# VectorE adds epsilon to the layer norm's variance, and GpSimd keeps only the power

## The chip, the cores and the metric

One Trainium2 chip, eight cores. The program runs on all eight, each with one batch row of the input; nothing is exchanged between them. The metric is the device time of the slowest core in microseconds (us).

## The reference

The input x is 8 rows of 512 tokens with 128 channels. Four residual blocks follow each other, each over a layer norm without gain or bias:

```python
x = x + attn_a(_layernorm(x))      # linear attention, 16 heads, and a 3-tap convolution
x = x + ffn(_layernorm(x))         # 8 experts, top 2, hidden 256
x = x + attn_b(_layernorm(x))      # spiking block, with two layer norms of its own
x = x + ffn(_layernorm(x))         # the same experts again
def _layernorm(x, axis=-1, eps=1e-05):
    m = jnp.mean(x, axis=axis, keepdims=True)
    v = jnp.var(x, axis=axis, keepdims=True)
    return (x - m) / jnp.sqrt(v + eps)
```

attn_b computes three products R, K, V, runs each through a leaky integrate-and-fire recurrence over the tokens (a step halves, adds and resets at a threshold), multiplies by an output matrix, norms (ln1), goes through a hidden layer of 512 with the same recurrence twice, and norms again (ln2). So there are six norms in all. This change touches how `1 / sqrt(v + eps)` is made in each of them.

## The kernel before

Tokens lie on the 128 partitions, so one batch row is four tiles of 128 tokens by 128 channels. Behind the attention, the work is cut into two halves A and B of two tiles each. A mixture of experts over one half is a unit: A1 and B1 are the first, A2 and B2 the second. The five engines have a program each, written out by hand in order, and semaphores tie them together; nothing is scheduled by a tool.

A unit runs over the eight experts. TensorE makes the two up products of a chunk (`up`, lines 313 to 315, the first ones of a unit 412 to 416), ScalarE takes silu (L715), VectorE multiplies the two (`gate_product`, L1167, tile `hidden`), and TensorE goes on with the chunk after next only when that product is there (`gated`). The down products follow (L434). In A1 and B2 VectorE sums the experts up (L1187), in B1 and A2 ScalarE scales them (L744) and TensorE sums (L457).

The spiking recurrence is guessed in short segments and then checked. `segments` yields a chain of small VectorE instructions (L1238 and L1248), each waiting for the one before. `meanwhile()` puts the next step of the chain that is in `running` between other instructions, and `go_on` advances a chain by hand. TensorE fills its pauses with products that nobody reads (`keep_warm`, L325).

A layer norm is spread over two engines:

- `stats` on VectorE (L1029 to L1038): statistics of each tile (L1031), a step of a chain if one runs, a wait, then the aggregation of each tile into mean and variance `mv` (L1036), which raises `has_var`.
- `rstd` on GpSimd (L871 to L877): it waits for `has_var`, adds epsilon (L874), waits for itself, and raises to the power -0.5 (L876), which raises `has_rstd`.
- the user on VectorE: `normalise` (L1043) waits for `has_rstd`. In ln_g it is `g_stats`, which waits for `has_var` itself (L1381) before it scales (L1383), and `x3_stats` (L1392) for `has_rstd`.

There are eleven calls of `stats` and of `rstd`: ln_x once over four tiles, and ln_res0, ln_z, ln_a, ln_g and ln_res1 once for each half over two tiles. GpSimd's other work is memsets, the low parts of some expert weights (L881), a split of weights, sums with a bias (L887, L990), and waits for the checks of the recurrence. The order of VectorE's stages is the list from L1399 on. Around ln_res0 it is residual(A), norm_in(A1), residual(B), split_in(A1) (tile `x_lo`), lo_experts(3) (tile `experts_lo`, L1056), then the first gate product of A1. ln_z A stands between the last weighing of A1 and the first gate product of B1, with `z_norm(A)` behind two gate products. ln_z B stands before the end of the first chain and `rkv_check(A)`, inside which `z_norm(B)` runs.

Of the kernel before, what the change touches and what calls it, by code (L numbers as in the profile page):

```python
# [26 lines left out]
def build_program(nc, dram):  # L27
# [5 lines left out]
    ALU = mybir.AluOpType  # L33
# [5 lines left out]
    P = 128  # L39
    TILES = N // P  # L40
    GROUPS, _, PER_GROUP, UP = dram["experts"].shape
    E = GROUPS * PER_GROUP
    HID = UP // 2
# [5 lines left out]
    LN_EPS, ATT_EPS = 1e-5, 1e-6  # L49
# [16 lines left out]
    with ctx:  # L66
# [194 lines left out]
        def nothing(*_):  # L261
            pass
# [588 lines left out]
        def _(pool):  # L851
            st = Steps(pool, s.pool_steps)
            g = nc.gpsimd
# [17 lines left out]
            def rstd(ln, tiles, n=0):  # L871
                part_of = slice(tiles[0], tiles[-1] + 1)
                pool.wait_ge(ln.has_var[n], 1)
                st.did(g.tensor_scalar(ln.var[:, part_of], ln.mv[:, part_of, 1], LN_EPS, None, ALU.add))  # L874
                st.settle()
                g.tensor_tensor(ln.rstd[:, part_of], ln.var[:, part_of], minus_half[:, part_of], ALU.pow)\  # L876
                    .then_inc(ln.has_rstd[n], 1)  # L877

            def lo_experts(n):
                pool.wait_ge(s.experts_hi_done, n + 1)  # L880
                g.tensor_tensor(experts_lo[:, group(n)], experts_f[:, group(n)], experts_hi[:, group(n)].bitcast(fp32),  # L881
                                ALU.subtract).then_inc(s.pool_lo_done, 1)

            rstd(ln_x, ALL)
            pool.wait_ge(s.rows_loaded, 16)
            for j in ALL:
# [7 lines left out]
            for h in (A, B):  # L894
                rstd(ln_res[0], tiles_of(h), h)
# [92 lines left out]
            def x2_with_bias(h):  # L988
                for j in tiles_of(h):
                    last = g.tensor_tensor(x2_plus_b[:, j], moe_out[0][:, j], ln2_b, ALU.add)  # L990
                last.then_inc(of_half[h].x2b_done, 1)

            rstd(ln_z, tiles_of(A), A)
            rstd(ln_z, tiles_of(B), B)
            prove_in_front(A)
# [14 lines left out]
        def _(dve):  # L1010
            st = Steps(dve, s.dve_steps)
            chains = [Steps(dve, to.chain) for to in of_half]
            v = nc.vector
            running = []

            def go_on(chain, steps=None):

                while steps is None or steps > 0:
                    if next(chain, StopIteration) is StopIteration:
                        return False  # L1020
                    steps = None if steps is None else steps - 1
                return True

            def meanwhile(steps=1):

                for chain in running:
                    go_on(chain, steps)

            def stats(ln, src, tiles, n=0):  # L1029
                for j in tiles:  # L1030
                    ins = v.bn_stats(ln.stats[:, j], src(j))  # L1031
                st.did(ins)
                meanwhile()
                st.settle()
                for j in tiles:
                    ins = v.bn_aggr(ln.mv[:, j], ln.stats[:, j])  # L1036
                ins.then_inc(ln.has_var[n], 1)
                meanwhile()  # L1038

            def normalise(ln, dst, src, tiles, done, n=0):  # L1040
                dve.wait_ge(ln.has_rstd[n], 1)
                for j in tiles:
                    ins = v.tensor_scalar(dst(j), src(j), ln.mv[:, j, 0:1], ln.rstd[:, j:j + 1],  # L1043
                                          ALU.subtract, ALU.mult)
                ins.then_inc(done, 1)
# [13 lines left out]
            def attention():  # L1059
                dve.wait_ge(s.x_loaded, 16)  # L1060
                stats(ln_x, lambda j: x_tok[:, j], ALL)
                dve.wait_ge(s.consts_loaded, 16)
                v.tensor_scalar(centre[:], ident, 1.0 / C, None, ALU.subtract).then_inc(s.centre_done, 1)
# [49 lines left out]
            def residual(h, bank):  # L1113
                dve.wait_ge(of_half[h].proj_ps, 1)
                dve.wait_ge(s.xb_done, 1)
                st.did(v.tensor_tensor(flat(part(res[0], h)), bank[:, 0:HN], flat(part(x_plus_b, h)), ALU.add))
                st.settle()
                stats(ln_res[0], lambda j: res[0][:, j], tiles_of(h), h)
# [191 lines left out]
            def z_stats(h):  # L1310
                dve.wait_ge(s.weighed, (h + 1) * E)
                stats(ln_z, lambda j: moe_out[0][:, j], tiles_of(h), h)
# [200 lines left out]
```

## Time and profile before

| what | value |
|---|---|
| median of 3 runs (lowest to highest) | 190.35 us (190.22 to 190.37) |
| the profiled execution's own time | 190.37 us |
| its span, slowest of 8 cores (all: 186.9 to 188.6) | 188.6 us |
| TensorE busy | 158.7 us, 84% |
| VectorE busy | 151.4 us, 80% |
| ScalarE busy | 65.5 us, 35% |
| GpSimd busy | 27.7 us, 15% |
| mean granted clock of TensorE, by core | 0.943 to 0.964 of full speed |

The time is longer than the span by what lies around the first and the last instruction. Busy shares are averages over stages with different limits; which engine ends a stage is read from the chain of waits and from the timeline of that stage. All rows below are of core 3, the slowest.

### The profile page before, as it was taken

The page shows a single profiled execution, that of the slowest core. Times are in us where ns is not written, and L with a number is a line of the kernel's source. Part 1 is how long each engine was busy: PE and PEld are TensorE (multiplying, and loading weights), DVE is VectorE, ACT ScalarE, POOL GpSimd, SP SyncE. Part 2 cuts the span into 40 slices and gives each one's busy share as a digit, 9 for nine tenths or more (in the row PEclk, how much of TensorE's full clock was granted, in tenths as well). Part 3 has the DMA queues.
Part 4 walks back from the last instruction along what each step waited for, and adds up shares of the span by engine and source line. Part 5 has one row for each costly group of instructions (what it writes and reads, how often), then busy time and mean ns, then how long its engine had stood idle before and what let it go on. Part 6 is the DMA issues. An engine that isn't in the chain of part 4 may idle for free.

```text
span 188.6 us, 3252 instructions; the slowest of 8 cores (186.9 to 188.6 us)
## 1 busy us (share of the span) xinstructions
PE 158.7 (84%) x1037; PEld 122.6 (65%) x1037; DVE 151.4 (80%) x632; ACT 65.5 (35%) x182; POOL 27.7 (15%) x58
## 2 busy tenths in 40 slices
PE   7999979999899999776029883599689999999994
PEld 2666749999799995433003451334379987899993
DVE  1596977766779998998999989999997896637663
ACT  4168325232555441406100026200135542453330
POOL 4244750530200002030000110001100001200000
PEclk9999999999999999999856998559999999999999
DMA  5999100000000000000000000000000000000000
GB/s 95 196 355 327 48 0 2 0 5 0 0 3 2 0 0 3 0 3 0 0 0 0 2 3 0 0 0 0 0 2 5 0 0 5 0 28 3 2 0 28
DMA packets 2818, 5.27 MB, mean 28 GB/s; under 512 B 368, under 2 KB 1648, under 8 KB 2672
## 3 DMA queue, kind: packets, MB, share of 16 engines
q1 hardware_dynamic: 2800, 5.06, 9.7%
q8 instruction: 8, 0.13, 0.3%
q14 instruction: 10, 0.08, 0.1%
HBM read 4.80 MB, written 0.26 MB: 27 GB/s over the span
## 4 chain that ended last, share of the span: by engine, by line
PE 48%; DVE 42%; issue 4%; ACT 2%; POOL 2%; POOLq 0%; DVEq 0%
PE down_bank L434 13%; DVE seg_v L1248 8%; DVE warm_u L1238 5%; PE up_a L313 3%; PE up_b L313 3%; PE up_b L314 3%; PE up_b L315 3%; PE up_a L314 3%; PE up_a L315 3%; PE side L457 3%; PE down_bank L325 2%; DVE experts_lo L1056 2%; DVE experts_f L1238 2%; DVE rkv_u L1274 2%; DVE hidden L1167 2%
## 5 line engine op out<-in xcount | busy, mean ns | idle before, releaser
L325 PE MATMUL down_bank<-warmer 128*128 128x512 bf16 x128 | 36.8, 435 | 11.2 <-DVE rkv_u L1238 9.9
L434 PE MATMUL down_bank<-down_w,hidden 128*128 128x128 f32 x240 | 32.1, 277 | 0.7 <-DVE hidden L1167 0.4
L325 PEld LDWEIGHTS down_bank<-warmer 128*128 128x128 bf16 x128 | 13.3, 108 | 27.9 <-DVE rkv_u L1238 10.3
L434 PEld LDWEIGHTS down_bank<-down_w,hidden 128*128 128x128 f32 x240 | 29.4, 191 | 1.3 <-issue 1.1
L1248 DVE SCALAR_TENSOR_TENSOR seg_v<-warm_u 128x64 f32<-128x64 f32 (+2 forms) x106 | 21.0, 214 | 0.9
L715 ACT ACTIVATE silu<-up_a 128x256 f32<-128x256 f32 x32 | 12.3, 385 | 24.0 <-PE up_a L315 19.1
L313 PE MATMUL up_a<-x_hi,experts_lo 128*128 128x256 f32 x56 | 18.8, 336 | 1.1 <-DVE hidden L1167 1.1
L313 PE MATMUL up_b<-x_hi,experts_lo 128*128 128x256 f32 x64 | 18.4, 288 | 0.0
L315 PE MATMUL up_b<-x_lo,experts_hi 128*128 128x256 f32 x64 | 18.0, 281 | 0.0
L314 PE MATMUL up_b<-x_hi,experts_hi 128*128 128x256 f32 x64 | 18.0, 281 | 0.0
L1167 DVE TENSOR_TENSOR hidden<-silu,up_a 128x256 f32<-128x256 f32 x32 | 13.3, 417 | 4.8 <-ACT silu L715 4.7
L1167 DVE TENSOR_TENSOR hidden<-silu,up_b 128x256 f32<-128x256 f32 x32 | 13.4, 418 | 4.4 <-ACT silu L715 4.4
L314 PE MATMUL up_a<-x_hi,experts_hi 128*128 128x256 f32 x56 | 15.7, 281 | 0.0
L315 PE MATMUL up_a<-x_lo,experts_hi 128*128 128x256 f32 x56 | 15.7, 281 | 0.0
L715 ACT ACTIVATE silu<-up_b 128x256 f32<-128x256 f32 x32 | 12.3, 384 | 9.3 <-PE up_b L315 8.5
L744 ACT ACTIVATE weighted<-down_bank,comb 128x128 f32<-128x128 f32 x30 | 9.4, 364 | 12.0 <-PE down_bank L434 12.0
L313 PEld LDWEIGHTS up_b<-x_hi,experts_lo 128*128 128x128 f32 x64 | 12.1, 189 | 0.3 <-DVE hidden L1167 0.2
L314 PEld LDWEIGHTS up_b<-x_hi,experts_hi 128*128 128x128 f32 x64 | 12.1, 189 | 0.0
L315 PEld LDWEIGHTS up_b<-x_lo,experts_hi 128*128 128x128 f32 x64 | 12.0, 188 | 0.0
L313 PEld LDWEIGHTS up_a<-x_hi,experts_lo 128*128 128x128 f32 x56 | 10.6, 189 | 2.1 <-DVE hidden L1167 1.4
L1238 DVE SCALAR_TENSOR_TENSOR warm_u<-seg_v,f_steps 128x64 f32<-128x64 f32 x50 | 11.1, 222 | 0.5
L1238 DVE SCALAR_TENSOR_TENSOR warm_u<-seg_v,rkv_in 128x32 f32<-128x32 f32 (+2 forms) x51 | 11.1, 245 | 0.3
(235 smaller groups left out, 300.5 us busy)
## 6 DMA issues: line engine op xcount, KB each, us to landing
experts_f<-in_experts SPq DMA_DIRECT2D x4, 512.0 KB, 10.0
down_w<-in_down SPq DMA_DIRECT2D x1, 1024.0 KB, 11.3
x_tok<-in_x SPq DMA_DIRECT2D x1, 256.0 KB, 3.1
attn_w<-in_attn_w SPq DMA_DIRECT2D x1, 256.0 KB, 5.0
rkvo_w<-in_rkvo SPq DMA_DIRECT2D x1, 256.0 KB, 10.7
lif_w<-in_lif_w SPq DMA_DIRECT2D x1, 256.0 KB, 10.9
lif_f<-in_lif_w SPq DMA_DIRECT2D x1, 256.0 KB, 11.4
out_x<-moe_out SPq DMA_DIRECT2D x2, 128.0 KB, 1.9
```

Of the source, the lines that this page charges most:

```text
L313: mm(out, w_lo, m_hi, start=True, stop=False)
L314: mm(out, w_hi, m_hi, start=False, stop=False)
L315: return mm(out, w_hi, m_lo, start=False, stop=True)
L325: mm(bank[:], warmer[:, 0:P], warmer[:], start=True, stop=True)
L434: last = mm(down_bank[:, at * C:(at + 1) * C], hidden[:, e % 2, c, j * P:(j + 1) * P], down_w[:, e, c], start=(c == 0), stop=(c == CHUNKS ...
L457: mm(where, ident, flat(weighted[:, e % 2]), start=False, stop=(e == weighed_aside(u) - 1))\
L715: activation(silu[:, c, span(u.half)], up_banks[c][0][:, 0:HN], ACT.Silu).then_inc(s.silu_done, 1)
L744: last = activation(weighted[:, e % 2, at], down_bank[:, at * C:(at + 1) * C], ACT.Copy, scale=comb[:, j, e:e + 1])
L1056: v.tensor_tensor(experts_lo[:, group(n)], experts_f[:, group(n)], experts_hi[:, group(n)].bitcast(fp32), ALU.subtract).then_inc(s.dve_lo_ ...
L1167: v.tensor_tensor(hidden[:, e % 2, c, span(u.half)], silu[:, c, span(u.half)], up_banks[c][1][:, 0:HN], ALU.mult).then_inc(s.gated, 1)
L1238: done[n] = chain.did(v.scalar_tensor_tensor(u_i, seg_v[h][:, c:d, 0:count], HALF, x_i, ALU.mult, ALU.add))
L1248: done[n] = chain.did(v.scalar_tensor_tensor(seg_v[h][:, c:d, 0:count], u_i, V_TH, u_i, ALU.is_lt, ALU.mult))
```

## The change

Each call of `stats` gets a VectorE instruction more and each call of `rstd` a GpSimd instruction and a wait less. `has_var` is raised by VectorE's addition in place of the aggregation. VectorE waits for its own aggregation before the addition; the step of a running chain, if any, stands between the aggregation and that wait.

```diff
@@ -871,8 +871,6 @@
             def rstd(ln, tiles, n=0):
                 part_of = slice(tiles[0], tiles[-1] + 1)
                 pool.wait_ge(ln.has_var[n], 1)
-                st.did(g.tensor_scalar(ln.var[:, part_of], ln.mv[:, part_of, 1], LN_EPS, None, ALU.add))
-                st.settle()
                 g.tensor_tensor(ln.rstd[:, part_of], ln.var[:, part_of], minus_half[:, part_of], ALU.pow)\
                     .then_inc(ln.has_rstd[n], 1)
 
@@ -1034,8 +1032,11 @@
                 st.settle()
                 for j in tiles:
                     ins = v.bn_aggr(ln.mv[:, j], ln.stats[:, j])
-                ins.then_inc(ln.has_var[n], 1)
+                st.did(ins)
                 meanwhile()
+                st.settle()
+                part_of = slice(tiles[0], tiles[-1] + 1)
+                v.tensor_scalar(ln.var[:, part_of], ln.mv[:, part_of, 1], LN_EPS, None, ALU.add).then_inc(ln.has_var[n], 1)
```

## Rows read from the trace of the kernel before

**Rows 1.** The page: the chain that ended last, and one costly group.

```profile
PE 48%; DVE 42%; issue 4%; ACT 2%; POOL 2%; POOLq 0%; DVEq 0%
...
L1248 DVE SCALAR_TENSOR_TENSOR seg_v<-warm_u 128x64 f32<-128x64 f32 (+2 forms) x106 | 21.0, 214 | 0.9
```

**Rows 2.** Timeline, two small VectorE instructions (start, duration, what [idle before, releaser]).

```profile
51.24 0.16 DVE L1140 TENSOR_TENSOR lead<-best 128x2 f32<-128x2 f32 x1
51.32 0.08 DVE L1144 MATCH_VALUE_LOAD best_no<-best,scores 128x8 f32 x1
```

**Rows 3.** Timeline around ln_res0, halves A and B.

```profile
23.22 0.25 DVE L1036 BATCH_NORM_AGGREGATE ln_res_mv<-ln_res_stats 128x2 f32<-128x6 f32 x2
23.56 0.22 POOL L874 TENSOR_SCALAR ln_res_var<-ln_res_mv 128x2 f32<-128x2 f32 x1 [1.17 <-DVE ln_res_mv L1036]
23.87 0.72 POOL L876 TENSOR_TENSOR ln_res_rstd<-ln_res_var,minus_half 128x2 f32<-128x2 f32 x1
24.62 0.60 DVE L1043 TENSOR_SCALAR resn<-res,ln_res_mv,ln_res_rstd 128x128 f32<-128x128 f32 x2 [1.15 <-POOL ln_res_rstd L876]
...
26.28 0.39 DVE L1129 TENSOR_TENSOR x_lo<-side,x_hi 128x256 fp32r<-128x256 f32 x1
...
26.59 1.22 DVE L1056 TENSOR_TENSOR experts_lo<-experts_f,experts_hi 128x1024 fp32r<-128x1024 f32 x1
...
26.75 1.62 POOL L876 TENSOR_TENSOR ln_res_rstd<-ln_res_var,minus_half 128x2 f32<-128x2 f32 x1
...
27.72 0.41 DVE L1167 TENSOR_TENSOR hidden<-silu,up_a 128x256 f32<-128x256 f32 x1
```

**Rows 4.** Timeline around ln_z A, at the start of unit B1.

```profile
47.85 0.25 DVE L1036 BATCH_NORM_AGGREGATE ln_z_mv<-ln_z_stats 128x2 f32<-128x6 f32 x2
...
48.02 0.39 DVE L1167 TENSOR_TENSOR hidden<-silu,up_a 128x256 f32<-128x256 f32 x1
...
48.46 0.39 PE L313 MATMUL up_a<-x_hi,experts_lo 128*128 128x256 f32 x1 [0.27 <-DVE hidden L1167]
```

**Rows 5.** Timeline around ln_z B.

```profile
74.05 0.37 DVE L1248 SCALAR_TENSOR_TENSOR seg_v<-rkv_u 128x32 f32<-128x32 f32 x2
...
76.03 0.44 PE L319 MATMUL side<-consts,xn 128*128 128x128 f32 x2 [0.54 <-DVE xn L1043]
```

**Rows 6.** Timeline around ln_a A and the chain behind it.

```profile
83.01 0.17 DVE L1248 SCALAR_TENSOR_TENSOR seg_v<-warm_u 128x48 f32<-128x48 f32 x1
...
83.22 0.24 DVE L1238 SCALAR_TENSOR_TENSOR warm_u<-seg_v,rkv_in 128x48 f32<-128x48 f32 x1
83.48 0.72 POOL L876 TENSOR_TENSOR ln_a_rstd<-ln_a_var,minus_half 128x2 f32<-128x2 f32 x1
...
84.05 0.21 DVE L1248 SCALAR_TENSOR_TENSOR seg_v<-warm_u 128x48 f32<-128x48 f32 x1
84.23 0.73 DVE L1043 TENSOR_SCALAR k_tok<-side,ln_a_mv,ln_a_rstd 128x128 f32<-128x128 f32 x2
...
88.65 0.20 DVE L1242 COPY warm_u<-f_steps 128x64 f32<-128x64 f32 x1 [0.19 <-ACT f_steps L808]
```

**Rows 7.** Timeline, the norm of ln_a B.

```profile
109.72 0.73 DVE L1043 TENSOR_SCALAR k_tok<-side,ln_a_mv,ln_a_rstd 128x128 f32<-128x128 f32 x2 [0.22 <-POOL ln_a_rstd L876]
```

**Rows 8.** Timeline, VectorE in ln_g A and ln_res1 A.

```profile
130.38 0.61 DVE L1383 SCALAR_TENSOR_TENSOR x_tok<-side,ln_g_mv,rows 128x128 f32<-128x128 f32 x2
...
131.48 0.61 DVE L1392 SCALAR_TENSOR_TENSOR res<-x_tok,ln_g_rstd,x_plus_b 128x128 f32<-128x128 f32 x2
...
134.04 0.60 DVE L1043 TENSOR_SCALAR resn<-res,ln_res_mv,ln_res_rstd 128x128 f32<-128x128 f32 x2
```

**Rows 9.** Timeline, TensorE and VectorE in ln_g B and ln_res1 B.

```profile
160.39 0.19 PEld L313 LDWEIGHTS up_a<-x_hi,experts_lo 128*128 128x128 f32 x1 [0.25 <-DVE hidden L1167]
...
163.14 0.60 DVE L1043 TENSOR_SCALAR resn<-res,ln_res_mv,ln_res_rstd 128x128 f32<-128x128 f32 x2 [0.50 <-POOL ln_res_rstd L876]
...
163.79 0.44 PE L319 MATMUL side<-consts,resn 128*128 128x128 f32 x2 [0.40 <-DVE resn L1043]
```

## The prediction

> **What bounds the kernel now.** I read the chain of waits first: it is 48% TensorE and 42% VectorE and only 2% GpSimd [rows 1]. So the end is set by VectorE and TensorE taking turns, and GpSimd counts only in the short stretches where one of them stands still for a reciprocal root. Then I read the GpSimd lines of the norm, and after that the timeline around each of the eleven norm calls (ln_x once; ln_res0, ln_z, ln_a, ln_g and ln_res1 once for each half). For each call the reader should ask two things: what does VectorE do right behind the aggregation, and who takes the root, and was it late?
>
> **What moves, and its price.** Eleven GpSimd additions go, with the wait between each and its power. Today the sequence, at ln_res0 A, is: the aggregation ends at 23.22 + 0.25 = 23.47; the GpSimd addition starts at 23.56 (0.09 for the crossing); the power starts at 23.87 (0.31 later) and takes 0.72; the consumer starts at 24.62, 0.03 behind it [rows 3]. In the new order VectorE waits for its own aggregation, adds, and GpSimd crosses over once, with the power.
>
> No VectorE addition of two columns is in the trace. The nearest row is a two-column subtraction that waits for its own engine: it starts 0.03 behind the end of what it reads, lasts 0.16, and the next independent instruction starts 0.08 behind its start [rows 2]. I take these. For the duration I keep as ends 0.08, the instruction right after it [rows 2], and 0.22, what the same addition takes on GpSimd [rows 3]. Less than nothing is excluded, because VectorE loses no instruction.
>
> Two numbers follow:
> - The power starts 0.03 + 0.16 + 0.09 = 0.28 behind the aggregation's end, against 0.09 + 0.31 = 0.40 now. The root comes 0.12 sooner where VectorE has nothing in between.
> - VectorE's next instruction used to start 0.08 behind the start of the last aggregation, overlapping it. Now it waits for that aggregation (0.16), 0.03, and the addition's slot (0.08): 0.27 instead of 0.08, so **0.19 later**. Where one step of a spike chain (meanwhile) already stands between, the addition falls into the gap in which the next step waits for that one, and costs nearly nothing.
>
> **The eleven calls, one by one.** The sum is made against the profiled execution's own 190.37 (span 188.6 and 1.8 around it); the median of the runs shown is 190.35, so nothing changes in going over to it.
>
> 1. ln_x: VectorE's next real work is a copy that waits for TensorE, and the root is there well before xn, which stands behind two such copies. The addition lies in that cover: 0. Without the cover it would be 0.19.
> 2. ln_res0 A and B, one path. The root of A was waited for, so resn comes 0.12 sooner. Behind it VectorE does half B's residual, statistics and aggregation, then x_lo at 26.28, then experts_lo at 26.59, then the first gate product at 27.72, with no idle time [rows 3]. The addition of B stands in that row: +0.19. Net +0.07, and x_hi, being ready earlier, is not late next. GpSimd's power for B starts earlier too, but its user comes in a gap behind two gate products: 0. I take **+0.06** (rounding of the starts).
> 3. ln_z A: the aggregation starts at 47.85, the first gate product of B1 at 48.02, and TensorE's next expert starts at 48.46 after idling for that product [rows 4]. VectorE's row shows no idle time, so silu was not late. The gate product moves 0.19, TensorE moves with it, and the chain then stays on TensorE to the end of B1. Queued behind the waiting addition are both gate products. The root itself has slack. **+0.19**.
> 4. ln_z B: behind the aggregation the spike chain's end starts at once (74.05), then the rescan and z_norm, without a gap, and TensorE idled 0.54 for z_norm's output at 76.03 [rows 5]. The root comes early and is not waited for. **+0.19**.
> 5. ln_a A: a chain step starts at 83.01 and the next at 83.22 [rows 6]. The aggregation ends at 83.09, so the addition starts at 83.12 and the next step need not move. k_tok began at 84.23, 0.03 behind the power (83.48 + 0.72). The power could be 0.11 sooner, but k_tok can't start before 0.13 behind the chain step at 84.05 [rows 6], at 84.18. That helps what follows: the filling by ScalarE is what VectorE idled for at 88.65 [rows 6]. **-0.05**.
> 6. ln_a B: VectorE stood idle 0.22 for the root before k_tok at 109.72 [rows 7]. The addition is held 0.02 or 0.03 by the chain step before it, so the root is 0.09 sooner, and k_tok with it; the chain's last steps stand behind k_tok. **-0.09**.
> 7. ln_g A, then ln_res1 A. g_scaled waits for has_var, which now stands for the addition: it starts 0.04 behind the aggregation's end at 130.38 today [rows 8]. Then it starts behind the chain step (130.39), the addition (0.16) and 0.04, at 130.59: 0.20 later. The residual at 131.48 was waiting for the root (0.04 behind it); now VectorE's own two chain steps are late next and it starts at 131.62, 0.14 later. In ln_res1 the chain step covers the addition and the power is 0.09 sooner; resn at 134.04 was bound by the root [rows 8]. 0.14 - 0.09 gives 0.05, and the chain steps, late by 0.09 to 0.14, are just as near. **+0.07**. TensorE waits for resn to start A2.
> 8. ln_g B, then ln_res1 B. The same wait on has_var puts g_scaled and the gate product behind it 0.19 later, and TensorE's weight load waited 0.25 for that product before 160.39 [rows 9]. The later residual and statistics inherit it. Then the root was waited for (0.50 idle before resn at 163.14) and comes 0.11 to 0.12 sooner: 0.19 - 0.11 [rows 9]. The 0.19 on TensorE's expert disappears in TensorE's own wait for resn (0.40, at 163.79). **+0.08**.
>
> Sum: 0.06 + 0.19 + 0.19 - 0.05 - 0.09 + 0.07 + 0.08 = **+0.45 us**. 190.37 + 0.45 = 190.82, by the median 190.80. The VectorE duration enters at items 2, 3, 4, 7 and 8, more weakly where only the slot counts. With 0.08 for 0.16 the sum falls by up to 0.4, to 190.4; with 0.22 it rises by up to 0.3, to 191.1.
>
> **Where a rule and a row part.** At ln_res0 B the power today starts 0.16 behind the start of experts_lo (26.75 against 26.59) and takes 1.62, where the one at 23.87, of the same shape, takes 0.72 [rows 3]: VectorE's subtraction with two inputs from memory kept GpSimd out. Now the power would start some 0.13 before experts_lo. The trace shows what a power that is first does: the chain step at 84.05, which has two such inputs too, ran wholly inside the power that began at 83.48 and took 0.21, no more than the mean of its line, 214 ns over 106 of them [rows 1, 6]. So I charge nothing. The Trainium skill (SBUF — State Buffer, section "SBUF: two separate sides") says that of two such instructions the one that starts first has the shared ports for all of its duration and the other blocks fully. This case's trace agrees for experts_lo first; for the power first, the step at 84.05 speaks against it; by the page's rule the time would be that of the first rival below.
>
> **The rivals.**
> - *The power holds the ports* (slower still). experts_lo would wait until the power ends: 0.72 - 0.13 = 0.59 more before the first gate product, which TensorE waits for. 190.8 + 0.6 = 191.4. For it: the 1.62. Against it: the step at 84.05. It decides once the power is issued before experts_lo. Chance 0.10.
> - *A TensorE stage makes good what it lost* (no change to be seen). If one of the two 0.19 of ln_z is taken up by another wait in B1 or in rkv_check, the sum is 0.26, 190.6. Against it: neither stretch shows idle time behind the site on the engine that leads. For it: the chain changes engines often, and each wait that is only just last hides some hundredths. Chance 0.24.
> - *The shorter root wins* (faster). If VectorE's additions slip into its latency gaps at all places, as behind the chain steps, only the roots count: 0.12 at ln_res0 A, 0.05 and 0.09 at ln_a, 0.09 at ln_res1 A, 0.11 at ln_res1 B, -0.46: 189.9. For it the wait for the aggregation would have to cost nothing. The point of decision is the start of the first gate product of B1: if it stays 0.08 behind the last aggregation's start, this is the case. Against it: the overlap seen today at 48.02 [rows 4] is exactly what the wait ends. Chance 0.08.
> - The forecast has 0.58.
>
> **From cases to numbers.** A measurement of this kernel can tell about 0.2% (0.4 us) from no change. The forecast's 0.45 lies just beyond that, with three quarters and more of its cases above: 0.46 slower, 0.12 same. The port rival is 0.10 slower; the second is 0.22 same and 0.02 slower; the third 0.06 faster and 0.02 same. Together 0.06 faster, 0.36 same, 0.58 slower. The range, 190.4 to 191.3, holds both ends of the addition's price and the second rival, and leaves out the third and most of the first.
>
> **What would show it.** Right: a two-column VectorE addition of about 0.16, 0.03 behind each aggregation; the power 0.28 behind the aggregation's end; the gate product at 48.02 and the chain step at 74.05 about 0.19 later against their aggregations; g_scaled 0.2 behind where it was; k_tok of half B earlier. Wrong: an addition of 0.08 or 0.25, an experts_lo of over 1.8 us behind ln_res0 B, or a gate product that still overlaps the aggregation. If the power took longer now that it waits for another engine, the exposed roots would give nothing back and the sum would be near 0.8.

## The result: slower by 0.7 us, and the profile after

The changed kernel took 191.20 us (median of 20 runs, 190.61 to 192.38 but for one at 204.21), the kernel before 190.38 beside it (20 runs, 190.10 to 191.65). The ratio is 1.0038, 95% interval 1.0020 to 1.0057, so +0.72 us (0.38 to 1.09). Run again beside another set, it took 190.73 against 190.14, ratio 1.0034 (1.0021 to 1.0047), +0.65. Ratios and their intervals leave out single executions that a disturbance lengthened; medians are of all runs. The forecast was 190.8, +0.45, from 190.4 to 191.3: the right side, inside the range, and some 0.2 to 0.3 short.

The profiled execution took 190.71; its longest core had a span of 188.9. The page's line of busy times, and its chain that ended last:

```profile
PE 157.7 (83%) x1037; PEld 123.0 (65%) x1037; DVE 152.6 (81%) x643; ACT 65.5 (35%) x182; POOL 24.8 (13%) x47
...
PE 54%; DVE 37%; issue 3%; ACT 3%; POOL 1%; DVEq 0%; POOLq 0%
```

The eleven additions have moved: VectorE has 643 instructions, GpSimd 47, which were 632 and 58. VectorE is busy for 1.2 us more (151.4 before), GpSimd for 2.9 less (27.7 before). GpSimd's share of the chain falls from 2% to 1% [rows 1]. Neither total says what the time did. That is read at the sites.

The timeline of the changed kernel, core 6, around the ten calls behind ln_x (start us, duration us, then what, and in brackets the idle time before it and who ended it). Its lines behind the norm stand 1 higher than before's; the aggregation is L1034, the addition L1039, the power L874:

```profile
22.62 0.25 DVE L1034 BATCH_NORM_AGGREGATE ln_res_mv<-ln_res_stats 128x2 f32<-128x6 f32 x2
22.91 0.17 DVE L1039 TENSOR_SCALAR ln_res_var<-ln_res_mv 128x2 f32<-128x2 f32 x1
23.15 0.72 POOL L874 TENSOR_TENSOR ln_res_rstd<-ln_res_var,minus_half 128x2 f32<-128x2 f32 x1 [1.36 <-DVE ln_res_var L1039]
23.91 0.60 DVE L1044 TENSOR_SCALAR resn<-res,ln_res_mv,ln_res_rstd 128x128 f32<-128x128 f32 x2 [0.83 <-POOL ln_res_rstd L874]
...
25.93 0.70 POOL L874 TENSOR_TENSOR ln_res_rstd<-ln_res_var,minus_half 128x2 f32<-128x2 f32 x1 [2.06 <-DVE ln_res_var L1039]
26.09 1.22 DVE L1057 TENSOR_TENSOR experts_lo<-experts_f,experts_hi 128x1024 fp32r<-128x1024 f32 x1
...
47.34 0.25 DVE L1034 BATCH_NORM_AGGREGATE ln_z_mv<-ln_z_stats 128x2 f32<-128x6 f32 x2
47.62 0.17 DVE L1039 TENSOR_SCALAR ln_z_var<-ln_z_mv 128x2 f32<-128x2 f32 x1
47.70 0.42 DVE L1168 TENSOR_TENSOR hidden<-silu,up_a 128x256 f32<-128x256 f32 x1
48.18 0.39 PE L313 MATMUL up_a<-x_hi,experts_lo 128*128 128x256 f32 x1 [0.50 <-DVE hidden L1168]
...
73.60 0.25 DVE L1034 BATCH_NORM_AGGREGATE ln_z_mv<-ln_z_stats 128x2 f32<-128x6 f32 x2
73.88 0.17 DVE L1039 TENSOR_SCALAR ln_z_var<-ln_z_mv 128x2 f32<-128x2 f32 x1
73.96 0.40 DVE L1249 SCALAR_TENSOR_TENSOR seg_v<-rkv_u 128x32 f32<-128x32 f32 x2
75.97 0.44 PE L319 MATMUL side<-consts,xn 128*128 128x128 f32 x2 [0.77 <-DVE xn L1044]
...
82.98 0.17 DVE L1249 SCALAR_TENSOR_TENSOR seg_v<-warm_u 128x48 f32<-128x48 f32 x1
83.10 0.17 DVE L1039 TENSOR_SCALAR ln_a_var<-ln_a_mv 128x2 f32<-128x2 f32 x1
83.19 0.24 DVE L1239 SCALAR_TENSOR_TENSOR warm_u<-seg_v,rkv_in 128x48 f32<-128x48 f32 x1
83.35 0.71 POOL L874 TENSOR_TENSOR ln_a_rstd<-ln_a_var,minus_half 128x2 f32<-128x2 f32 x1 [1.15 <-DVE ln_a_var L1039]
83.99 0.21 DVE L1249 SCALAR_TENSOR_TENSOR seg_v<-warm_u 128x48 f32<-128x48 f32 x1
84.11 0.72 DVE L1044 TENSOR_SCALAR k_tok<-side,ln_a_mv,ln_a_rstd 128x128 f32<-128x128 f32 x2
...
129.96 0.19 DVE L1239 SCALAR_TENSOR_TENSOR warm_u<-seg_v,f_steps 128x64 f32<-128x64 f32 x1
130.07 0.17 DVE L1039 TENSOR_SCALAR ln_g_var<-ln_g_mv 128x2 f32<-128x2 f32 x1
130.28 0.61 DVE L1384 SCALAR_TENSOR_TENSOR x_tok<-side,ln_g_mv,rows 128x128 f32<-128x128 f32 x2
...
162.74 0.70 POOL L874 TENSOR_TENSOR ln_res_rstd<-ln_res_var,minus_half 128x2 f32<-128x2 f32 x1 [2.27 <-DVE ln_res_var L1039]
163.47 0.60 DVE L1044 TENSOR_SCALAR resn<-res,ln_res_mv,ln_res_rstd 128x128 f32<-128x128 f32 x2 [0.15 <-POOL ln_res_rstd L874]
```

The two profiled cores began their work at different times, so only distances within one trace compare, and there are two to read at each site.

- **From the aggregation to the power.** At ln_res0 A the pair of aggregations starts at 22.62 and ends at 22.87, the addition starts 0.04 behind that, and the power 0.28 behind it; before, the power was 0.40 behind it [rows 3].
- **From the aggregation to VectorE's own next instruction.** At ln_z A the gate product now stands 0.36 behind the start of the aggregations, where it stood 0.17 behind [rows 4]. TensorE's idle time before the next expert grew from 0.27 to 0.50. At ln_z B the end of the chain stands 0.36 behind it (73.60 and 73.96), where before the step at 74.05 [rows 5] stood 0.16 behind aggregations that start at 73.89, and TensorE's wait for xn grew from 0.54 to 0.77. The aggregations at ln_z B in the kernel before, core 3:

```profile
73.89 0.25 DVE L1036 BATCH_NORM_AGGREGATE ln_z_mv<-ln_z_stats 128x2 f32<-128x6 f32 x2
```

One core of each kernel can mislead, so I took the same distances on all eight. The kernel's stages are cut at VectorE's instructions; each length is the mean of 8 cores. The cores agree within 0.03 us in all rows but two: the second, in the kernel before, and the one with two lengths.

| stage (VectorE, start to start) | before | after | difference | forecast |
|---|---|---|---|---|
| residual A to resn A1 | 2.370 | 2.252 | -0.118 | |
| resn A1 to first gate product of A1 | 3.126 | 3.325 | +0.199 | item 2 in all: +0.06, came +0.08 |
| statistics of ln_z A to first gate product of B1 | 0.688 | 0.883 | +0.195 | item 3: +0.19 |
| from there to statistics of ln_z B | 25.350 | 25.383 | +0.033 | 0 |
| statistics of ln_z B to xn B | 2.015 | 2.237 | +0.222 | item 4: +0.19 |
| statistics of ln_a A to k_tok A | 1.935 | 1.839 | -0.096 | item 5: -0.05 |
| statistics of ln_a B to k_tok B | 1.914 | 1.797 | -0.117 | item 6: -0.09 |
| statistics of ln_g A to resn A2 | 4.473 | 4.536 | +0.063 | item 7: +0.07 |
| resn A2 to statistics of ln_g B | 24.41 or 24.90 | 24.41 or 24.90 | see below | 0 |
| statistics of ln_g B to resn B2 | 4.683 | 4.755 | +0.072 | item 8: +0.08 |

The rows add up to +0.45: +0.08 + 0.195 + 0.033 + 0.222 - 0.096 - 0.117 + 0.063 + 0.072. The stages between them, not shown, differ by less than 0.02, but for the one from k_tok B to the statistics of ln_g A: there one core of the changed kernel is 0.34 longer than the others, which makes +0.04 in the mean. So the sum of the sites came as forecast, and the measured time holds 0.2 to 0.3 more than the sites. The stage from resn A2 on has two lengths, and a core has one or the other: 1 of 8 cores had the long one before, 2 of 8 after.

In the second row two cores of the kernel before needed 3.22 and the other six 3.10, while in the changed kernel all need 3.32 to 3.35. The two are also the cores with the shortest spans (186.9 and 187.0). On the six that can set the time the row grew by 0.22 and the first one shrank by 0.11, so item 2 came to +0.11 there, and the sum to +0.48.

### The profile page after: what moved, and what is told of

It reads as the page before. It is cut to its first block, busy times and chain, and to the rows that moved or that the text cites. A ratio compares the mean times of both kernels' runs of the same rounds, so it can differ in the third digit from the quotient of the medians.

```text
span 188.9 us, 3252 instructions; the slowest of 8 cores (187.0 to 188.9 us)
## 1 busy us (share of the span) xinstructions
PE 157.7 (83%) x1037; PEld 123.0 (65%) x1037; DVE 152.6 (81%) x643; ACT 65.5 (35%) x182; POOL 24.8 (13%) x47
## 4 chain that ended last, share of the span: by engine, by line
PE 54%; DVE 37%; issue 3%; ACT 3%; POOL 1%; DVEq 0%; POOLq 0%
PE down_bank L434 14%; DVE seg_v L1249 8%; DVE warm_u L1239 5%; PE down_bank L325 4%; PE up_a L313 4%; PE up_b L313 4%; PE up_b L314 4%; PE up_b L315 4%; PE up_a L314 3%; PE up_a L315 3%; PE side L457 3%; DVE experts_lo L1057 2%; DVE rkv_u L1275 2%; PE side L319 2%; DVE experts_f L1239 2%
## 5 line engine op out<-in xcount | busy, mean ns | idle before, releaser
L325 PE MATMUL down_bank<-warmer 128*128 128x512 bf16 x128 | 36.3, 430 | 11.2 <-DVE rkv_u L1239 9.9
L1188 DVE SCALAR_TENSOR_TENSOR acc<-down_bank,comb,acc 128x128 f32<-128x128 f32 x24 | 7.3, 346 | 5.0 <-PE down_bank L434 5.0
```

Source lines behind the costliest of these rows:

```text
L325: mm(bank[:], warmer[:, 0:P], warmer[:], start=True, stop=True)
L1188: ins = v.scalar_tensor_tensor(target[:, j], bank[:, 0:C], comb[:, j, e:e + 1], source[:, j], ALU.mult, ALU.add)
```

## The experiments

The experiments put the addition on VectorE for some of the norms alone. They share this edit of the changed kernel, in which only the test differs:

```diff
+        def on_vector(ln, n):
+            return ln is ln_z
...
                 pool.wait_ge(ln.has_var[n], 1)
+                if not on_vector(ln, n):
+                    st.did(g.tensor_scalar(ln.var[:, part_of], ln.mv[:, part_of, 1], LN_EPS, None, ALU.add))
+                    st.settle()
...
+                if on_vector(ln, n):
                     st.did(ins)
                     meanwhile()
                     st.settle()
...
+                else:
+                    ins.then_inc(ln.has_var[n], 1)
+                    meanwhile()
```

**1. ln_z alone** (`return ln is ln_z`, as above).

> Only the two calls of ln_z have VectorE's addition; the other nine are as before. Theory of the forecast (the wait for the aggregation and the addition's slot stand in VectorE's row, nothing gives them back): from the statistics of ln_z A to the first gate product of B1 0.88 us in place of 0.69, from the statistics of ln_z B to z_norm of B 2.23 in place of 2.02, every other stage as before, total +0.4 us, 190.8. Rival (a later wait takes the loss up): the two stages grow the same, but B1 or the stretch behind z_norm shrinks by some 0.2, total +0.2 or less. Rival (the additions are free and the slower median of the changed kernel comes from the stages up to the first norm): total within 0.1 of before.

It took 191.09 us (6 runs) against 190.39, ratio 1.0042 (1.0029 to 1.0055), +0.80. The two sites came as in the changed kernel: the gate product +0.194, xn B +0.224, all others as before. That is +0.42 to 0.45, and the time lost nearly twice that. The rest was in a place that the edit does not touch. Core 2, in A2:

```profile
136.91 0.23 DVE L1259 SCALAR_TENSOR_TENSOR seg_v<-experts_f 128x64 f32<-128x64 f32 x1
137.35 0.42 DVE L1178 TENSOR_TENSOR hidden<-silu,up_b 128x256 f32<-128x256 f32 x1 [0.21 <-PE up_a L318]
```

The same two in the kernel before, core 1:

```profile
136.62 0.22 DVE L1248 SCALAR_TENSOR_TENSOR seg_v<-experts_f 128x64 f32<-128x64 f32 x1
136.76 0.41 DVE L1167 TENSOR_TENSOR hidden<-silu,up_b 128x256 f32<-128x256 f32 x1
```

From step to gate product it is 0.44 instead of 0.14, on all 8 cores. The product's inputs had been there for long, and the releaser named in the brackets is only the last to be done by the profile. With it the stage is 24.70 on five cores where it was 24.41, and 24.9 to 25.1 on the other three. So +0.45 at the sites and +0.29 here, 0.74 against 0.80 measured.

**2. Only where the root was waited for or a chain step covers the addition** (ln_res0 A, ln_a, ln_res1).

```diff
-            return ln is ln_z
+            return ln is ln_a or ln is ln_res[1] or (ln is ln_res[0] and n == 0)
```

> VectorE's addition only where its user waits for the root and the addition has cover: ln_res0 half A, both of ln_a, both of ln_res1. ln_x, ln_res0 half B, ln_z and ln_g are as before. Theory of the forecast: residual A to norm A1 2.25 in place of 2.37, ln_a A 1.84 in place of 1.94, ln_a B 1.80 in place of 1.91, ln_res1 A 0.05 sooner, ln_res1 B 0.11 sooner, and no stage longer: -0.5 us, 189.9, faster than both kernels. Rival (TensorE or a filling by ScalarE is late next everywhere): each gain is gone one stage later, total within 0.1 of before. Rival (a VectorE addition costs about 0.2 wherever it stands): +0.5, 190.9.

It took 189.82 us (median of 12 runs) against 190.39, ratio 0.9977 (0.9960 to 0.9994). The sites gave -0.125 at ln_res0 A, 0 at ln_res0 B and ln_z, -0.096 and -0.118 at ln_a, -0.078 and -0.132 at ln_g with ln_res1: -0.55. This is faster than both kernels, so it was run once more:

> VectorE's addition only at ln_res0 A, ln_a and ln_res1, a second time, beside the next kernel. Theory: stages as in its first run, 0.55 us less than before in all, total 0.4 to 0.6 less than before. Rival (its first result was the chip's or the moment's): total within 0.2 of before.

189.86 us (12 runs, 189.31 to 190.22) against 190.47, ratio 0.9957 (0.9935 to 0.9979). The differences of the two medians, 0.57 and 0.61, are what the sites add up to. The shorter root is worth somewhat more than it was priced at (0.46), and the whole loss of the change lies in the other calls: ln_res0 B, ln_z and ln_g.

**3. The wait alone.** The kernel before, with its GpSimd addition, and with a VectorE wait for its own aggregation at ln_z.

```diff
                 ins.then_inc(ln.has_var[n], 1)
                 meanwhile()
+                if ln is ln_z:
+                    dve.wait_ge(ln.has_var[n], 1)
```

> The kernel before, with one wait more at each ln_z: VectorE waits for its own aggregation before it goes on; the addition stays on GpSimd. Theory of the forecast (0.19 is 0.11 of waiting for the aggregation and 0.08 of the addition's slot): from the statistics of ln_z A to the first gate product 0.80 us, between the 0.69 of the kernel before and the 0.88 of the changed one; from the statistics of ln_z B to z_norm of B 2.13, between 2.02 and 2.24. Rival (the addition alone is the price): 0.69 and 2.02, as before. Rival (the wait alone is the price): 0.88 and 2.24.

A single run, 191.07 us (against 190.14), whose time tells little; the stages are what it was for. Statistics to gate product: 0.802, between 0.688 without anything and 0.883 with the addition. Statistics to xn B: 2.172, between 2.015 and 2.237. Core 0, at ln_z A:

```profile
46.85 0.25 DVE L1040 BATCH_NORM_AGGREGATE ln_z_mv<-ln_z_stats 128x2 f32<-128x6 f32 x2
47.13 0.42 DVE L1180 TENSOR_TENSOR hidden<-silu,up_a 128x256 f32<-128x256 f32 x1
```

The product stands 0.28 behind the start of the pair and no longer overlaps it. So of the +0.195 at A, 0.114 is the wait and 0.081 the addition's slot; of the +0.222 at B, 0.157 and 0.065. The first chain step at B moved by 0.118 with the wait alone, as much as the product at A; the other 0.04 came between it and xn. Most of the price is not the addition but that VectorE must let its aggregation finish.

**4. ln_x back on GpSimd** (`return ln is not ln_x`).

> The changed kernel with ln_x as before (GpSimd adds there). Theory of the forecast (ln_x costs nothing, its addition lies under the wait for TensorE): the same as the changed kernel in every stage behind the first norm, total 0.4 over before, and no difference in the stages before it beyond that between cores. Rival (the later centre matrix on VectorE holds TensorE's second product up): the stretch from the arrival of x to the first norm is 0.1 to 0.2 shorter than in the changed kernel, and the runs near 192.3 us that the changed kernel had are gone.

190.84 us (11 runs) against 190.39, ratio 1.0033 (1.0016 to 1.0049). Behind the first norm no stage of the table but the one with two lengths differs from the changed kernel by more than 0.01. Ahead of it the cores differ from each other by about 1 us, so that a tenth can't be told there by the stages. The timelines of the changed kernel tell a little more: the addition delays the `centre` matrix by 0.20 on all eight cores, but the copy behind it still finds VectorE idle, waiting for TensorE, for 0.20 to 0.76 on six; on the other two, where TensorE's product came early, it follows without a pause. So item 1 is 0 on most cores, and not under cover on all.

**5. g_scaled without its wait.** In the changed kernel has_var stands for the addition, but g_scaled reads the mean alone, which the aggregation has left. Its wait can go: VectorE has itself waited for the aggregation, ahead of the addition.

```diff
-                dve.wait_ge(ln_g.has_var[h], 1)
```

> The changed kernel without the wait of ln_g's scaling for has_var; the aggregation has been waited for just before, so mean and variance are there. Theory of the forecast (the loss in ln_g is the wait for the addition's end, the addition itself takes a slot of 0.07): the scaling starts 0.07 to 0.1 behind the addition's start in place of 0.2; from the statistics of ln_g A to the norm of A2 4.43 to 4.48 in place of 4.54, from those of ln_g B to the norm of B2 4.66 in place of 4.76; total 0.15 to 0.2 less than the changed kernel. Rival (the addition occupies VectorE for its whole 0.17): both stages stay within 0.03 of the changed kernel.

190.54 us (10 runs) against 190.39, ratio 1.0006 (0.9993 to 1.0020). ln_g A to resn A2 fell to 4.396, from 4.536, and ln_g B to resn B2 to 4.621, from 4.755: -0.27 against the changed kernel, where 0.15 to 0.20 was expected. (Experiment 4, the changed kernel but for ln_x, took 190.84 beside it.) Core 0:

```profile
129.78 0.17 DVE L1039 TENSOR_SCALAR ln_g_var<-ln_g_mv 128x2 f32<-128x2 f32 x1
129.86 0.60 DVE L1383 SCALAR_TENSOR_TENSOR x_tok<-side,ln_g_mv,rows 128x128 f32<-128x128 f32 x2
```

The scaling starts 0.08 behind the addition's start instead of 0.21. What hurt at ln_g was that a reader of the mean waited for an instruction that makes the variance. Half A is then faster than before the change (4.473), since the root is sooner.

**6. The changed kernel again**, for its size and its stages.

> The changed kernel unchanged, a second time. Theory: every stage behind the first norm repeats to 0.02 us, total 0.4 to 0.6 over before. Stages that come in two lengths (the first expert products of A2, 24.41 or 24.90 on a core; the stretch before the first norm) differ again from core to core. Rival (the changed kernel causes the runs near 192.3 us, in which one core starts late): again about one run in four lies there; if not, they are rare in every kernel.

190.73 us (5 runs) against 190.14, ratio 1.0034 (1.0021 to 1.0047). Every stage of the table came within 0.01 of the first time, but for the one with two lengths, where 1 core of 8 was long instead of 2. Five of the first 20 times lay at 192.3, none of these five; one of 11 of experiment 4 and one of 6 of experiment 1 did too. In that last one (192.59) the profile has one core at 190.8, whose work began late with its load of consts; and beside the last set of runs five of 29 times of the kernel before lay at 191.6 to 191.9. So I don't count these to the change, though they are 5 of the changed kernel's 25 times and 6 of 88 of the kernel before (with 191.65 of its first 20), which does not rule out that the change has a part in them. Without the five and the 204.21 the median of the first 20 is 191.0, 0.6 over the kernel before, as in the second set.

**7. The place of the stall.** Experiment 1 with 16 one-column memsets on VectorE at the very start, while it waits for x. If the 0.29 in A2 belongs to what runs there, it stays; if it belongs to the position in VectorE's program, it moves.

```diff
+                for n in range(16):
+                    v.memset(pad[:, n:n + 1], 0.0)
                 dve.wait_ge(s.x_loaded, 16)
```

> The kernel with VectorE's addition at ln_z alone, and 16 one-column VectorE memsets ahead of its wait for x, where VectorE stands idle for over 3 us. In that kernel a gate product of A2 started 0.29 us late on all eight cores with all its inputs there, a loss that neither the kernel before nor the changed one has. Theory (the stall hangs on where the instruction lies in VectorE's program): the 0.29 at that gate product is gone, the stage from the norm of A2 to the statistics of ln_g B is 24.41 (24.90 on some cores) in place of 24.70; total about 0.3 less, 190.8. Rival (the stall comes from the addition at ln_z by way of the timing of another engine): it stays at 24.70.

190.83 us (4 runs) against 190.14, ratio 1.0040 (1.0025 to 1.0054): no gain. But the stage in A2 fell to 24.37 on all cores, and B2 grew, 22.82 where it was 22.57; A1 and B1 were each 0.1 shorter than in experiment 1. Core 2:

```profile
138.00 0.22 DVE L1262 SCALAR_TENSOR_TENSOR seg_v<-experts_f 128x64 f32<-128x64 f32 x1
138.15 0.41 DVE L1181 TENSOR_TENSOR hidden<-silu,up_b 128x256 f32<-128x256 f32 x1
...
170.98 0.26 DVE L1170 TENSOR_TENSOR pick<-pick,top_w 128x16 f32<-128x16 f32 x2 [0.44 <-DVE pick L1164]
```

The gate product is back at 0.15 behind its step, and a small operation in B2 now stands idle for 0.44 for what its own engine had done long before. The stall went with the position, not with the work.

The traces hold a clue to what it is. Counting VectorE's recorded instructions with their waits, the stalled one is number 572 in experiment 1 and number 700 here, 128 apart, and in experiment 1 numbers 188 and 700 start late as well (0.30 and 0.35, both made good a little further on). Behind the start of each of these, on all eight cores, DMA queue 14 moves one packet of 8 KB, of the kind "instruction": 0.64 to 0.94 us behind, on most cores 0.65 to 0.67. Windows around that packet, first experiment 1, core 2 (the product at 137.35), then this kernel, core 2 (the operation at 170.98), then the kernel before, core 1; the last number is GB/s, and 8 KB in 0.1 us are 82:

```profile
138.00:138.10 0.10, 0.10 (x2) 0.10 (x3) 0.10 (x1) 0.00 (x0) 0.00 (x0) 1.00 0.35 82
...
171.60:171.70 0.10, 0.07 (x1) 0.00 (x0) 0.10 (x1) 0.10 (x1) 0.00 (x0) 1.00 0.25 82
...
137.70:137.80 0.10, 0.10 (x3) 0.10 (x2) 0.10 (x2) 0.00 (x0) 0.00 (x0) 1.00 0.25 82
```

In the kernel before the packet comes 0.68 behind the chain step at 137.09, the instruction next to the gate product at 136.76: one place further on, where the product's own 0.41 covers the time. So the stall goes with the loading of VectorE's program in blocks, and two instructions more move the edge of a block from a covered place to an exposed one. That the loading causes it is read from these coincidences; no run forced it.

**8. The two lengths of A2.** In cores with the long form TensorE's first expert products behind the norm run slowly. Windows of the kernel before, core 7, one with the long form (stretch in us; busy time and instructions of PE, PEld, DVE, ACT, POOL; granted clock; DMA share; GB/s):

```profile
134.00:136.00 2.00, 2.00 (x10) 1.49 (x11) 1.79 (x8) 0.38 (x1) 0.00 (x0) 0.75 0.00 0
136.00:138.00 2.00, 2.00 (x11) 2.00 (x11) 1.77 (x8) 0.77 (x2) 0.00 (x0) 0.50 0.00 0
138.00:140.00 2.00, 2.00 (x17) 1.97 (x16) 1.85 (x9) 0.77 (x2) 0.00 (x0) 0.90 0.01 4
```

The granted clock is 0.50 in 136 to 138, the lower level of 1.2 GHz, and 0.90 behind it; the products stand 0.21 apart there against 0.12. To see whether TensorE's idling ahead of A2 brings it on, I gave the version of experiment 2 more filler products there:

```diff
-            keep_warm(20)
+            keep_warm(26)
```

> VectorE's addition only at ln_res0 A, ln_a and ln_res1, as in the kernel that was faster than both, and 26 in place of 20 filling products on TensorE before A2, so that it idles some 0.3 us there and not 1.7. Theory (the cores that need 24.90 and not 24.41 for A2's stage run its first products at TensorE's lower level, because it idled before): no core, or fewer than 1 in 8, needs 24.90; total 0.1 to 0.3 less than without, 189.6. Rival (the level hangs on something else): two or three cores of eight still need 24.90, total the same 189.8.

> The same with 26 in place of 20 filling products ahead of A2, a second time: its spans were as short as without them, 186.8 to 188.5 us, but four of its five timed runs lay 2.5 to 3.3 us over their longest span, where every other kernel's lie 1.8 over it. Theory (that surplus belongs to the moment, not to the kernel): this time 1.8 over the span, total 0.5 to 0.7 less than before. Rival (it belongs to the kernel): again 2.5 to 3.3 over the span, total slower than before. On A2: if TensorE's idle time sets its level there, again no core of eight needs 24.90 for that stage.

The first profile showed no core with the long form, and spans of 186.8 to 187.8, but the time was 191.11 (6 runs against 190.14, ratio 1.0047, 1.0032 to 1.0062). The second took 190.64 (12 runs against 190.47, ratio 1.0001, 0.9976 to 1.0025) and had two cores that needed 25.07 and 25.17 for A2. That is not the long form: their granted clock in A2's first products was 1.00. There TensorE had been at the lower level before (granted 0.50 to 0.58 in 126 to 130), was still busy with the filler when resn was ready, and started the norm's product 0.77 and 0.88 behind resn's end, where it is 0.06 in the kernel before.

So none of 16 cores with 26 fillers had the lower level in A2's first products. Of the 88 cores in the other eleven profiles 21 had it (granted 0.69 or 0.70 in the 5 us behind x_lo, against 1.00), and on each of the 21 TensorE had stood idle for 1.73 to 1.89 us ahead of the norm's product; with the fillers it idled for 0.45 at most. This speaks for the theory, but idle time alone does not decide: many cores with an idle time as long kept the higher level. The filler did not gain anything: the slowest core's span was 188.12 and 188.77 in the mean of its two sets, where it was 188.15 and 188.04 in those of experiment 2. In five of the first's six runs, and in 4 of the second's 12, the time exceeded the longest span by 2.0 to 3.3 us, where it is 1.7 to 1.9 in all others; why, stays open.

**9. The addition of ln_z on VectorE, but later.** If the price is the wait, it should vanish where other work stands between: behind the first gate product of B1, and behind one chain step at ln_z B.

```diff
-            mixture(B1, {(0, 1): lambda: z_norm(A),
+            mixture(B1, {(0, 0): lambda: z_var(A), (0, 1): lambda: z_norm(A),
...
             z_stats(B)
+            go_on(rkv_a, 1)
+            z_var(B)
             go_on(rkv_a)
```

> VectorE's addition at ln_z alone, but later in VectorE's row: at half A behind the first gate product of B1, at half B behind one step of the chain that follows. Theory of the forecast (the price is the wait for the aggregation right behind it; elsewhere only the slot of 0.07 to 0.08 is left): from the statistics of ln_z A to the first gate product 0.69 us as in the kernel before, from those of ln_z B to z_norm of B 2.02 to 2.10; total within 0.15 of before, unless a stall of about 0.3 falls on an exposed instruction as it did with the other placement. Rival (a VectorE addition costs 0.2 wherever it stands): the two stages give 0.69 and 2.2, and B1 is 0.2 longer.

190.69 us (10 runs) against 190.47, ratio 1.0006 (0.9986 to 1.0026). Statistics to first gate product: 0.688, the length of before; to xn B: 2.078, +0.06. Core 2:

```profile
47.03 0.25 DVE L1037 BATCH_NORM_AGGREGATE ln_z_mv<-ln_z_stats 128x2 f32<-128x6 f32 x2
47.20 0.39 DVE L1178 TENSOR_TENSOR hidden<-silu,up_a 128x256 f32<-128x256 f32 x1
47.51 0.16 DVE L1048 TENSOR_SCALAR ln_z_var<-ln_z_mv 128x2 f32<-128x2 f32 x1
47.57 0.41 DVE L1178 TENSOR_TENSOR hidden<-silu,up_b 128x256 f32<-128x256 f32 x1
```

The first gate product overlaps the aggregation again, and the addition slips in for 0.06 between the products, where nothing waits for it. The stall in A2 is there too (24.71 on seven cores), which is why the time is not quite that of before.

## Why the prediction was right, and where it missed

**The price of an addition** was taken from a two-column subtraction [rows 2]: 0.03 behind what it reads, 0.16 long, slot 0.08. Measured: 0.03 to 0.04, 0.17, and 0.06 to 0.08. The power took 0.70 to 0.72 with another engine ahead of it, as before, so the case of 0.8 (a power that takes longer) did not come.

**Item 1** (ln_x, 0): right on most cores, by experiment 4. On 2 of 8 the cover that it names, VectorE's wait for TensorE, was used up.

**Item 2** (ln_res0, +0.06): +0.08, and +0.11 on the six cores that can set the time. Both halves of the argument hold, -0.118 for the sooner root and +0.199 for the addition of B in an unbroken row (+0.22 on the six, where 0.19 was in the sum).

**Item 3** (ln_z A, +0.19): +0.195 at the site, and the delay was not made good in B1; it grew by 0.033 there, for which the sum had 0. The premise that both gate products are queued behind the wait is what experiments 3 and 9 bear out: with the wait alone 0.114 of it is there, and with the addition behind the first product nothing.

**Item 4** (ln_z B, +0.19): +0.222. The term is mis-sized. The chain step behind the addition moved by 0.20, as priced; the rest came between it and xn, and it comes with the wait: in experiment 3 that step moved by 0.118 and xn by 0.157, where the wait's part of the sum was 0.11 (0.19 less the slot of 0.08).

**Item 5** (ln_a A, -0.05): -0.096, half of it missed. The step that failed is "k_tok can't start before 0.13 behind the chain step at 84.05". It does start just behind that step (84.11 against 83.99, 0.12), but the step was not fixed: it came 0.80 behind the chain step next to the addition, at 83.19, where it had been 0.83 behind [rows 6], and 0.12 for 0.13 adds the rest. The root, done at 84.06, would have allowed hardly more.

**Item 6** (ln_a B, -0.09): -0.117. Nothing is left of the 0.02 to 0.03 that was taken off for a chain step in front of the addition.

**Items 7 and 8** (+0.07, +0.08): +0.063 and +0.072. That g_scaled's wait on has_var is what makes them a loss is shown by experiment 5: without it they are -0.08 and -0.06.

**The sum** at the sites, +0.45, is met, though in part because misses cancel: items 2 to 4 came 0.09 dearer with what followed in B1, items 5 and 6 gave 0.07 more back.

**The measured +0.65 to +0.72** is 0.2 to 0.3 more than the sites. The step that missed it is in no item: the sum took everything outside the eleven calls as unchanged. Experiment 1 shows that this does not hold: two more instructions on VectorE brought a stall of 0.29 in A2, and experiment 7 shows it to follow the position in the program. In the changed kernel no such stall lengthens a stage on all cores. On one core (core 2, and core 5 the second time) the statistics of ln_g A came 0.3 late, waiting for a product of TensorE that ran at the lower level (granted 0.50 and 0.55 in 126 to 130, where core 1 had 0.91 and 1.00), and the long form of A2 was on 2 cores instead of 1, then on 1.

Part of the difference is the metric. In the second set the span, averaged over the eight cores and over all runs, rose from 187.73 to 188.18, by the +0.45 of the sites; the slowest core's span rose from 188.43 to 189.02, by 0.59. The slowest of eight also collects what happens on single cores, and the sum of the forecast had no term for that. In the first set the mean over the cores was 188.44 without the run at 204.21, and the kernel before has 187.7 to 187.8 in the three later sets (its spans beside the first are not on record): 0.6 to 0.7 more; what makes up that surplus is not settled.

**The rivals.** *The power holds the ports* fell. The power starts at 25.93, 0.16 ahead of experts_lo at 26.09, and experts_lo took 1.22 as before and began on time; the power took 0.70 where it had taken 1.62 [rows 3]. By the Trainium skill (SBUF — State Buffer, section "SBUF: two separate sides") the instruction that starts first would have had the shared ports for all of its 0.70, and experts_lo the rest of it to wait; the trace does not bear this out for a power of two columns. *The stage that makes good* fell as well: the 0.19 of ln_z A grew in B1, and with ln_z alone neither loss was made good at the sites (+0.45). *The shorter root wins* had its point of decision at the first gate product of B1, which went from 0.17 to 0.36 behind the aggregations' start; it is refuted for the change as made. For the five calls of experiment 2, where the root is waited for or a chain step gives cover, it is what happens: its -0.46 stands beside -0.55 at the sites and about -0.6 in the time.

## What to carry to other kernels

An operation that moves to the engine that feeds it saves a crossing (0.12 us here), but that engine must then let its own last result finish, and that wait (0.11 to 0.16) outweighed the addition's slot (0.08). So decide site by site: move it where someone waits for the result, or where a step that waits anyway stands between; leave it where the engine runs on without a gap. Look also at who else waits on the semaphore that moves with it: a reader that needs only the earlier result, like g_scaled, inherits the delay for nothing. And when an edit adds or takes instructions, a few tenths can appear on the same engine far away, so read all stages, not only the edited ones, before the mechanism is blamed, and look for the instruction packets of the DMA queues beside the place. Where the slowest of eight cores is the metric, read each stage on all eight.

## What the runs showed of the hardware that was not expected

**A stall that goes with the position in a program.** 0.29 us ahead of a VectorE instruction whose inputs were there, on all eight cores, in experiments 1 and 9; with 16 more small instructions at the start it was gone, and 0.25 appeared 34 us later. The stalled instructions are 128 places apart in VectorE's program, and an 8 KB instruction packet follows each by 0.64 us or more (experiment 7).

**Who gets in between.** Ahead of the first norm, VectorE's first experts_lo takes 1.22 or 3.41 us. The kernel before, its two experts_lo lines, core 3 and then core 0 (min/median/max in ns, first and last start in us):

```profile
L881 POOL TENSOR_TENSOR experts_lo<-experts_f,experts_hi x2: 2353/2359/2365, 16.6 to 18.9; 128x1024 fp32r<-128x1024 f32 x2
L1056 DVE TENSOR_TENSOR experts_lo<-experts_f,experts_hi x1: 3406/3406/3406, 18.9 to 18.9; 128x1024 fp32r<-128x1024 f32 x1
...
L881 POOL TENSOR_TENSOR experts_lo<-experts_f,experts_hi x2: 2367/2881/3395, 15.9 to 18.3; 128x1024 fp32r<-128x1024 f32 x2
L1056 DVE TENSOR_TENSOR experts_lo<-experts_f,experts_hi x1: 1215/1215/1215, 18.2 to 18.2; 128x1024 fp32r<-128x1024 f32 x1
```

On core 3 GpSimd's second one begins in the same tenth as VectorE's (18.9), takes its usual 2.36, and VectorE's is done only 1.1 behind its end. On core 0 VectorE's was first by a tenth, took 1.22, and GpSimd's took 3.395. Core 0 had the norm's aggregation of half A at 21.43, core 3 at 23.22, and core 0's span was 186.9 against 188.6. All 13 profiles say the same, 104 cores: on the 77 on which VectorE's began 0.01 to 0.05 behind GpSimd's it took 3.39 to 3.43, on the 27 on which it began at the same moment or up to 0.17 ahead it took 1.21 to 1.29, and the residual of half A stood 1.3 us sooner behind the attention's first products (11.6 against 12.9 in the mean). Less than a tenth of a microsecond in who comes first here is worth more than the whole change. No run here forced the order.
